# A result ring that shares the gather ring, and slots advanced by comparison on TensorE's sequencer

### What is the reference?

```python
xn = layernorm(x)                                  # 6250 x 256
# graph part: mean over incoming edges, 100000 edges sorted by dst
Wh = xn @ W + b
gnn = segment_sum(Wh[src], dst, 6250) / max(degree, 1)
# linear attention, 8 heads, over all 6250 rows
x = x + gnn + (elu(q)+1) @ kv / normalizer @ wo + bo
# mixture of 8 experts, each row to its best one, capacity C = ceil(1.25 * 6250 / 8) = 977
e, prb = argmax(softmax(layernorm(x) @ gate_w + gate_b))
kept = (position of the row among the rows of its expert) < 977
y = (relu(h @ w1[e] + b1[e]) @ w2[e] + b2[e]) * prb * kept
out = x + nan_to_num(y)
```

### What does the change do?

The slot positions of the gather ring and the one-hot ring, which TensorE's sequencer worked out with remainders for each group, are kept in two registers as element offsets: added to, and reduced by a comparison, a product and a subtraction. The operands are views with one dynamic offset. The waits count from one in place of adding one each time. One increment of a hold semaphore per group goes.

The tail's result ring has seven times four = 28 slots in place of four and lies in the gather ring's memory, with a wait for the last row scatter ahead of its use. Of the 44 stores of kept jobs, the first 8 go ahead of the remaining row scatters but after the last gather, the next 6 ahead of the very last scatter. The sync engine issues a job's weight load ahead of the next rows, and in the tail the bias load ahead of the weights. The plan counts up to 1024 rows of an expert, not 977.

```diff
+SENT = (8, 14)
-FB = 4
+FB = RING
+        got_of = [shared[:, 0:RING * D].bitcast(F16)[:, j * 2 * D:(RING - G + j + 1) * 2 * D] for j in range(G)]
-        fin = part_of(FB * D).rearrange("p (a d) -> p a d", a=FB)
+        fin = shared[:, 0:FB * D].rearrange("p (a d) -> p a d", a=FB)
+        one_of = [onehot[:, :, :, :].rearrange("p a b c -> p (a b c)")[:, j * P:(OQ * G - G + j + 1) * P] for j in range(G)]
@@ sync engine, a step of the loop
+                if weights:
+                    load_weights(t - T0 + 1, weights == "first")
                 if rows:
                     load_rows(t - T0 + 2, t * 16 - 16, rows == "first")
-                if weights:
-                    load_weights(t - T0 + 1, weights == "first")
@@ sync engine, tail
                 load_rows(i + (J0 + 2), 16 * NT + 16)
+                load_bias(i + J0)
                 load_weights(i + (J0 + 1))
-                load_bias(i + J0)
             end = sp.value_load(last_job, min_val=J0, max_val=J0 + NX * JOBS)
+            load_bias(n + (J0 - 2))
             load_weights(end)
-            load_bias(n + (J0 - 2))
@@ GpSimd, after the gathers
-                with g.Fori(g.snap(tile), NT) as t:
+                for j in range(SENT[0]):
+                    send_kept(j)
+                with g.Fori(g.snap(tile), NT - 1) as t:
                     event(t)
-            for j in range(KEPT):
+            for j in range(SENT[0], SENT[1]):
+                send_kept(j)
+            event(NT - 1)
+            for j in range(SENT[1], KEPT):
                 send_kept(j)
@@ TensorE, the sum of one group
-                    n = pe.snap(pair_r)
-                    pe.wait_ge(S["relayed"], f + 1)
-                    pe.sem_inc(S["pe_hold"], 1)
-                    pe.wait_ge(S["oh_ready"], n + 1)
+                    pe.wait_ge(S["relayed"], f)
+                    pe.reg_add(got_r, got_r, G * 2 * D)
+                    pe.reg_sub(got_r, got_r, (pe.snap(got_r) >= RING * 2 * D) * (RING * 2 * D))
+                    pe.wait_ge(S["oh_ready"], pair_r)
+                    pe.reg_add(one_r, one_r, G * P)
+                    pe.reg_sub(one_r, one_r, (pe.snap(one_r) >= OQ * G * P) * (OQ * G * P))
+                    got = pe.snap(got_r, min_val=0, max_val=(RING - G) * 2 * D)
+                    one = pe.snap(one_r, min_val=0, max_val=(OQ - 1) * G * P)
                     for j in range(G):
-                        m = pe.matmul(pA[:, :], onehot[:, n % OQ, j, :], gathered[:, (f % RQ) * G + j, :], start=False,
+                        m = pe.matmul(pA[:, :], one_of[j][:, bass.ds(one, P)], got_of[j][:, bass.ds(got, 2 * D)], start=False,
                                       stop=final and j == G - 1)
@@ TensorE, the start of a tile
-                    pe.reg_mov(now_r, lo)
-                    pe.reg_mov(last_r, lo + w % PACK - 1)
+                    pe.reg_mov(now_r, lo + 1)
+                    pe.reg_mov(last_r, lo + w % PACK)
+                    pe.reg_mov(got_r, (lo + (RQ - 1)) % RQ * (G * 2 * D))
@@ VectorE, plan (and the count of the tail's jobs, in the same way)
-                    k(v.scalar_tensor_tensor(pend[0:1, 0, :], pX[0:1, GW + NX:GW + 2 * NX], float(CAP), first_row[0:1, :], ALU.min, ALU.add))
+                    k(v.scalar_tensor_tensor(pend[0:1, 0, :], pX[0:1, GW + NX:GW + 2 * NX], float(SLOTS), first_row[0:1, :], ALU.min, ALU.add))
@@ VectorE, post, for a job of the tail
                     if r is not None:
+                        v.wait_ge(S["scat_done"], 16 * NT + 16)
+                        v.sem_inc(S["dve_hold"], 1)
                         v.wait_ge(S["fin_free"], j + 1)
```

More of the change, by code:

```diff
@@ L913, in _ @@
             pe.sem_inc(S["oh_slots"], OQ - 1)
-            with pe.register("held") as at_r, pe.register("pair") as pair_r, pe.register("now") as now_r, pe.register("last") as last_r:
-                pe.reg_mov(at_r, 0)
-                pe.reg_mov(pair_r, 1)
+            with pe.register("held") as at_r, pe.register("pair") as pair_r, pe.register("now") as now_r, pe.register("last") as last_r, \
+                 pe.register("one") as one_r, pe.register("got") as got_r:
+                pe.reg_mov(at_r, 1)
+                pe.reg_mov(pair_r, 2)
+                pe.reg_mov(one_r, 0)
                 def load_span(t):
@@ L938, in sum_start @@
                     lo = pe.snap(w // PACK)
-                    pe.reg_mov(now_r, lo)
-                    pe.reg_mov(last_r, lo + w % PACK - 1)
+                    pe.reg_mov(now_r, lo + 1)
+                    pe.reg_mov(last_r, lo + w % PACK)
+                    pe.reg_mov(got_r, (lo + (RQ - 1)) % RQ * (G * 2 * D))
                     at_ = pe.snap(at_r)
-                    with pe.If(at_ < lo):
-                        with pe.Fori(at_, lo) as f:
-                            pe.wait_ge(S["relayed"], f + 1)
+                    with pe.If(at_ < lo + 1):
+                        with pe.Fori(at_, lo + 1) as f:
+                            pe.wait_ge(S["relayed"], f)
                             pe.sem_inc(S["slots"], 1)
@@ L1659, in _ @@
                 v.wait_ge(S["plan_c"], PLANNED * K["plan_c"])
-                c(v.scalar_tensor_tensor(lg[0:1, 0, :], pX[0:1, GW + NX:GW + 2 * NX], float(CAP), first_row[0:1, :], ALU.min, ALU.add))
+                c(v.scalar_tensor_tensor(lg[0:1, 0, :], pX[0:1, GW + NX:GW + 2 * NX], float(SLOTS), first_row[0:1, :], ALU.min, ALU.add))
                 c(v.scalar_tensor_tensor(lg[0:1, 0, :], next_tile_[0:1, :], float(-P), lg[0:1, 0, :], ALU.mult, ALU.add))
```

### What did one profiled run look like?

The page is one execution under the profiler, slowest core; times in us unless marked ns, Lnnn a source line. Parts: engine busy times, 40 slices in busy tenths (PEclk is TensorE's granted clock), DMA queues, the critical chain, the costliest instruction groups (busy, mean ns, idle before and its releaser), DMA issues.

```text
span 1429.7 us, 33109 instructions
## 1 busy us (share of the span) xinstructions
PE 1118.5 (78%) x5801; PEld 788.8 (55%) x5802; DVE 828.1 (58%) x2795; ACT 554.1 (39%) x1433; POOL 920.5 (64%) x967
## 2 busy tenths in 40 slices
PE   3769876857767877888768778787888888888996
PEld 2456543534444445666545555565655665666885
DVE  6754432746757666667545555565666666666343
ACT  4822221322323223434334334443454454455342
POOL 4746776777777776767667676666766657622741
PEclk9579996979979889999989999999999999999998
DMA  7593334444545455645455555555554655644762
GB/s 221 193 294 104 104 104 128 121 137 125 148 138 157 145 152 166 191 136 170 151 167 148 165 177 170 159 177 164 180 175 156 204 166 171 203 143 136 237 213 89
DMA packets 143365, 231.72 MB, mean 162 GB/s; under 512 B 29824, under 2 KB 87329, under 8 KB 143248
## 3 DMA queue, kind: packets, MB, share of 16 engines
q0 software_dynamic: 42896, 115.65, 27.2%
q1 hardware_dynamic: 99118, 114.27, 25.6%
q10 hardware_dynamic: 1234, 0.66, 0.2%
HBM read 197.40 MB, written 35.08 MB: 163 GB/s over the span
## 4 chain that ended last, share of the span: by engine, by line
issue 25%; PE 22%; POOL 22%; DVE 13%; DMA 6%; ACT 3%; DVEq 3%; POOLq 3%; SPq 1%; ACTq 0%; PEldq 0%
POOL shared L597 18%; PE pA L928 6%; PE pH L1058 4%; DMA shared<-table,idx 4%; PE pY L1049 3%; POOL out_dram L544 3%; DVE shared L1429 3%; PE pQ L972 2%; PE pT L980 2%; DMA shared<-in_L_ffn_w_dram 1%; PE pD L986 1%; DVEq L1377 1%; PE pX L1026 1%; DVE shared L1435 1%; PE pH L908 1%
## 5 line engine op out<-in xcount | busy, mean ns | idle before, releaser
L597 POOL DMA_INDIRECT shared<-table,idx x784 | 767.2, 979 | 329.7 <-issue 286.2
L928 PE MATMUL pA<-shared,onehot 128*128 x976 | 284.3, 403 | 144.1 <-POOLq L577 81.2
L928 PEld LDWEIGHTS pA<-shared,onehot 128*128 x976 | 92.2, 99 | 321.8 <-issue 245.8
L1369 DVE TENSOR_TENSOR onehot<-tile_iota,dst_t 128x512 f32 x244 | 160.4, 695 | 104.3 <-PE pA L928 66.1
L1049 PE MATMUL pY<-w2s,shared 128*128 x864 | 207.3, 394 | 13.5 <-issue 9.3
L1058 PE MATMUL pH<-shared 128*128 128x128 f32 x1728 | 202.8, 275 | 5.5 <-DMA shared<-in_L_ffn_w_dram 5.4
L1058 PEld LDWEIGHTS pH<-shared 128*128 128x128 f32 x1728 | 201.3, 192 | 10.0 <-DMA shared<-in_L_ffn_w_dram 7.4
L1049 PEld LDWEIGHTS pY<-w2s,shared 128*128 128x128 f32 x864 | 164.9, 196 | 39.8 <-issue 18.0
L779 ACT ACTIVATE shared<-pH,b1s 128x128 f32<-128x128 f32 x432 | 122.1, 372 | 78.5 <-PE pH L1058 68.3
L714 ACT ACTIVATE shared<-pA 128x256 f32<-128x256 f32 (+1 forms) x49 | 20.7, 423 | 251.9 <-PE pA L928 251.9
L1411 DVE TENSOR_SCALAR tile_iota<-tile_iota 128x128 f32<-128x128 f32 x48 | 12.9, 269 | 181.6 <-PE pA L928 162.5
(11 more groups left out here) (251 smaller groups left out, 1644.1 us busy)
## 6 DMA issues: line engine op xcount, KB each, us to landing
shared<-in_L_ffn_w_dram SPq DMA_DIRECT2D x108, 512.0 KB
shared<-table,idx POOLq DMA_INDIRECT x784
w2s<-in_L_ffn_w_dram SPq DMA_DIRECT2D x8, 1024.0 KB, 7.0
rows<-rows_sb SPq DMA_DIRECT2D x7, 1040.0 KB, 14.7
shared<-rows SPq DMA_DIRECT2D x54, 130.0 KB
shared<-in_L_ffn_b_dram SPq DMA_DIRECT2D x54, 128.0 KB
shared<-in_x_dram SPq DMA_DIRECT2D x12, 512.0 KB, 8.3
table<-w2s SPq DMA_DIRECT2D x12, 512.0 KB, 3.8
```

The lines of the kernel that those rows point to most:

```text
L597: g.indirect_dma_start(gathered[:, s * G + j, :], None, table[:, :], bass.IndirectOffsetOnAxis(ap=idx[:, q * G + j:q * G + j + 1], axis=0) ...
L928: m = pe.matmul(pA[:, :], onehot[:, n % OQ, j, :], gathered[:, (f % RQ) * G + j, :], start=False, stop=final and j == G - 1)
L1369: v.tensor_tensor(onehot[:, n % OQ, :, :], tile_iota[:, :].rearrange("p (a n) -> p a n", a=1).broadcast_to([P, G, P]), dst_t[:, bass.ds(ch ...
```

### How long did it take before?

| | before |
|---|---|
| median of 3 (lowest, highest) | 1432.51 us (1428.54, 1433.97) |
| profiled execution | 1431.63 us, span 1429.7 us |
| PE busy | 1118.5 us, 78% |
| VectorE busy | 828.1 us, 58% |
| ScalarE busy | 554.1 us, 39% |
| GpSimd busy | 920.5 us, 64% |
| chain that ended last | issue 25%, PE 22%, POOL 22%, DVE 13%, DMA 6% |
| mean granted clock | 0.912 |

### What was predicted before the run?

The prediction took GpSimd to set the pace in early tiles, and TensorE in late tiles and the tail. Shorter sums at 9 us plus the tail's 3 us gave 12 us, or 1420 us, range 1409 to 1432 us.

### Faster or slower?

New time over old: 0.9695, so faster.

The changed kernel takes 1386.02 us (median of 4, 1384.98 to 1388.2) against 1430.53 us for the kernel before in the same comparison. The ratio is 0.9695, with a 95% interval of 0.9658 to 0.9733: about 44 us less, where 12 were forecast and 1409 us was the lower end of the range.

What follows compares the result with a forecast made beforehand.

Steps and rivals of the forecast that it cites:

- about 9 us: Main loop's last fifteen or so tiles: comparisons take about 0.25 us off each sum, 0.75 us per tile, about 9 us.
- I give it nothing: The plan's count: it may release a full tile of an overfull expert earlier; no gain was counted.
- The store queue did not end last: Fourteen stores move into idle gaps of GpSimd; pushed-back row scatters have room; no separate gain was counted.
- The tail's ring and bias order: Tail: bias load ahead of the weights and 28 result slots for four, together given 3 us.
- VectorE's wait for a slot: Tail: VectorE's wait for a free result slot goes away, mostly covered by matmuls; part of the 3 us.

### Why was the prediction wrong?

**The main cause of the outcome** is the order in which the sync engine loads a job's data in the main loop, which the prediction did not weigh at all. With only the weight load moved ahead of the next rows' load, the kernel took 1407.88 us against 1425.58 (ratio 0.9887, 0.9866 to 0.9908). Before, 1 MB of weights queued behind a wait for GpSimd's row scatter that they do not need. The sync engine's queue stood 143.4 us before such scatters between 550 and 1250 us, and 37.3 us with the order turned. In the whole changed kernel it stood 100.7 us there again, but now the weights go out ahead of it; loading the bias ahead of it too changed nothing (0.9679, where the changed kernel gave 0.9695 and 0.972). The order alone brought the last row scatter from 1314.2 to 1290.5 us, most of the way to the changed kernel's 1287.0, and left the 115 us behind it as they were.

The Trainium skill says (DMA: Bandwidth & Descriptors, section "Anatomy of one DMA", its path for transfers that GpSimd issues) that any wait on a semaphore is made by the issuing sequencer before it hands the transfer over. The trace of the kernel before agrees, for the queue of the sync engine: in the case looked at the queue stood 10.9 us until the scatter had landed, the rows' load went out 3.0 us after that scatter's issue, and the weights 1.4 us behind the rows, though their buffer had been free for 10 us. With all of the rows' waits put ahead of the weights again, but the weights still first, the ratio went back to 0.9957 (0.9933 to 0.9981). So the waits are about two thirds of it; the scatter's wait alone put ahead gave 0.9911 (0.9875 to 0.9946), the two others alone took nothing (0.9867).

**The failed step was "about 9 us" for the shorter sums**, together with two terms put at nothing, the order of the loads above and the plan's count below. The prediction took 0.25 us off each sum and counted it in the last fifteen tiles, because TensorE looked like the slower side there. (Fifteen tiles at 0.75 us are 11 us; the step from there to 9 was not worked out.) The size per sum was right: 1.83 us from sum to sum became 1.6. Its worth was not. With the registers changed alone, the kernel took 1427.38 us against 1425.58, ratio 1.0023 (1.0 to 1.0046). What the step overlooked is that TensorE itself waited for others: between 550 and 1250 us 42.8 us for gathers and 4.8 us for weights. With the registers alone these waits were 45.8 and 9.8 us, in single profiled executions, so the saving came back in part as waits, most of it for the weights that went out late. With the order and the plan's count already changed, the registers took the ratio from 0.978 to 0.9727, with overlapping intervals; taken out of the full change, they lost from 0.9695 (0.972 in a second measurement) to 0.9779. So they are worth about 0.5 to 0.8% once the loads no longer hold the loop, and nothing before.

**"I give it nothing", of the count up to 1024, was a missed term.** With the count alone the kernel took 1414.13 us against 1425.58 (0.9917, 0.9885 to 0.9948), and its weight loads went from 108 to 104: two jobs fewer. The reference's own choice sends 1305 and 1267 rows to two experts. With the count cut at 977 their eighth tile holds 977 - 7 * 128 = 81 rows and never counts as full, so the loop's plan, on finding no full tile, runs an empty job, and the two tiles run in the tail instead. Going through the plan with these rows gives five empty picks and 54 jobs at 977, three and 52 at 1024. The prediction could have seen a possible empty job from the code, but not from the profile, which shows only how many jobs there are.

**"The store queue did not end last" was true before and not of what comes after.** With the 14 stores put back behind the last scatter the changed kernel took 1395.66 us, ratio 0.9767 (0.9733 to 0.9802) against 0.9695 and 0.972. With two tail jobs fewer and no early stores, the stores are the last to finish. The last one goes out 5.0 us after the last pY in the kernel before, 7.5 us with the count alone, 10.7 us in the run with the stores put back, and 5.2 us in the changed kernel, which sends them early. Each tail store waits until the one before has landed and they go out 4.6 us apart, while a kept one, which waits for none, takes 1.29 us. The same section of the Trainium skill puts most of a transfer's fixed cost, about 2 us, into the confirmation that the data has landed. The run with the stores put back shows 2.2 to 4.6 us from the issue of a tail store of 128 KB to its landing, which begins near that figure and goes to over twice it.

**The tail's ring and bias order**, given 3 us, could not be measured: taken out one at a time they gave 0.9722 and 0.9714, where the changed kernel itself gave 0.9695 and 0.972. That VectorE's wait for a slot was mostly covered by matmuls was right: in the kernel before it waited once, 3.8 us, and TensorE 0.9 us for VectorE after it. With the stores sent early a ring of four has no such wait in its trace, so the larger ring had nothing left to give.

**The parts multiply out, within the noise.** Order and count together gave 0.978 (0.9887 times 0.9917 is 0.9805), with the registers 0.9727. The changed kernel, which has the early stores, ring and bias order besides, gave 0.9695 and 0.972. That last step is at most 0.3%, less than the 0.5 to 0.7% that putting the stores back cost; the intervals are too wide to settle which is nearer.

**What stays open.** TensorE itself waited only 4.8 us for weights between 550 and 1250 us, yet the order gave 17.7. The likely way is a circle: scatter, rows' load, weights, pH, the next sums, free slots, gathers, and GpSimd's next scatter, so that one delay comes back a tile later. With the order alone TensorE's waits for gathers fell from 42.8 to 27.5 us in the same stretch, and those for weights to nothing that the view lists, which fits; but with all waits ahead of the weights again the waits for gathers were 28.6 us, and most of the gain was gone, so this does not settle it. GpSimd's idle time beyond its 0.30 us between gathers fits the circle: between the 336th and the 783rd gather it adds up to 93 us before and 64 us with the order alone (taken from the two timelines, the idle time ahead of scatters included). But no run cut this circle at one place, so it is argued and not shown. Nor is it shown why the start order of the transfers alone is worth 0.4%, if it is.

### What carries over to other kernels?

On a queue that issues in order, a load pays for every wait in front of it, also for one that it does not need. List for each wait what stands behind it, and put first what depends on the least. When two engines hand work to each other through rings, the time of one piece can be worth nothing until the delays that reach both are gone, as the 0.23 us per sum were here; measure it with the others in place before it is counted or dropped. And where the work is chosen from data, count the pieces: two jobs fewer were worth 11.5 us by themselves here, where the cheaper register work by itself gave nothing.

### What did the runs show of the hardware that was not expected?

The distance of two sums on TensorE, 1.83 us for four matmuls of 512 columns that take 1.11 us together, is set by the sequencer. Two further matmuls in each sum left it at 1.83 us and the kernel's time at a ratio of 1.0 (0.9976 to 1.0025), while the mean granted clock rose from 0.912 to 0.936 in the profiled executions. An engine that is 78% busy took 488 more matmuls, of which the page of the changed kernel with them shows 151.9 us of busy time, without any cost to be seen. An indirect store of 128 rows that waits for the one before went out every 4.6 us (2.9 us of it landing), one that does not every 1.29 us.
